# Expert tiles of an adaLN block: plain float32 weights as the stationary operand, from a ring that VectorE fills

## What was changed

The routed experts' w1 and w3 are kept as they are (w13_all), loaded in periods 2 and 3; nothing is split. In the expert stage VectorE copies the 128x512 weights of a tile's expert into a ring of four (w13_own), three tiles ahead, and for that it loads the expert numbers into its registers. TensorE takes the ring's weights in four pieces as the stationary operand against the transposed rows, so the hidden values come out transposed already: the two transposes back and VectorE's copy behind them are gone, and VectorE's product writes the operand of the last product. GpSimd's small operation ahead of each transfer stays; its wait for the rows is gone.

```diff
-AHEAD, BEHIND_T, BEHIND_D = 2, 2, 3
+AHEAD, COPIED, BEHIND_D = 2, 3, 2
...
-        w13_hi = sb("w13_hi", [P, NEXP, NC * 2 * P], F32R)
-        w13_lo = sb("w13_lo", [P, NEXP, NC * 2 * P], F32R)
+        w13_all = sb("w13_all", [P, NEXP, NC * 2 * P])
+        w13_own = sb("w13_own", [P, NEXP, NC * 2 * P])
...
-                    if b == 1 and v >= HD // 2:
-                        load_w13(NSH + v - HD // 2 + 2)
-                    if b == 2 and v % 4 == 3:
-                        load_w13(NSH + v // 4 + 6)
+                    if b in (2, 3) and v % 2:
+                        load_expert((b - 2) * HD // 2 + v // 2)
...
             def first(q, u):                                      # TensorE
                 j = q * U + u
-                e = experts[BEHIND_D + u + q % LOAD * U]
-                wait(pe, s_thi, j + 1)
-                wait(pe, s_tlo, j + 1)
-                wait(pe, s_tG, j - 1)
-                w = bass.ds(e * 2 * HID, 2 * HID)
-                pe.matmul(ff[u % 2][:, :], t_lo[:, u % RING, :], w_hi[:, w], start=True, stop=False)
-                pe.matmul(ff[u % 2][:, :], t_hi[:, u % RING, :], w_hi[:, w], start=False, stop=False)
-                pe.matmul(ff[u % 2][:, :], t_hi[:, u % RING, :], w_lo[:, w], start=False, stop=True).then_inc(s_tf1, 1)
-
-            def G_T(q, u):
-                j = q * U + u
-                wait(pe, s_tG, j + 1)
-                wait(pe, s_tGT, j - 1)
-                for c in range(NC):
-                    ins = pe.transpose(ff[2 + u % 2][:, c * P:(c + 1) * P], t_G[:, u % RING, c * P:(c + 1) * P], ident[:, :])
-                ins.then_inc(s_tGt, 1)
+                wait(pe, s_tw, j + 1)
+                wait(pe, s_trT, j + 1)
+                wait(pe, s_tGT, j - RING + 1)
+                for c in range(2 * NC):
+                    ins = pe.matmul(ff[u % RING][:, c * P:(c + 1) * P], w13_own[:, u % RING, c * P:(c + 1) * P], t_rows[:, u % RING, :],
+                                    start=True, stop=True)
+                ins.then_inc(s_tf1, 1)
...
-            def split_w13(a, b):                                  # ScalarE, called 8 times in periods 1 and 2
-                for e in range(a, b):
-                    act.wait_ge(s_w13_in[e % 2], 16 * ((e - NSH) // 2 + 1))
-                    act.activation(w13_hi[:, e - NSH, :], w13_in[:, e % 2, :], ACT.Copy).then_inc(s_w13_hi, 1)
...
-            def split_w13(a, b):                                  # GpSimd, called 8 times in periods 1 and 2
-                for e in range(a, b):
-                    pool.wait_ge(s_w13_hi, e - NSH + 1)
-                    pool.tensor_tensor(w13_lo[:, e - NSH, :], w13_in[:, e % 2, :], w13_hi[:, e - NSH, :].bitcast(F32), ALU.subtract) \
-                        .then_inc(s_w13_lo, 1)
...
                     wait(pool, s_tcar, j)                         # GpSimd, per tile
                     wait(pool, s_ty, j + 1)
-                    wait(pool, s_trow[u], 16 * q + 16)
                     pool.tensor_tensor(carrier[:, 3:4], keep[:, 0:1], keep[:, 0:1], ALU.mult).then_inc(s_tcar, 1)
...
+            def load_experts(a, z):                               # VectorE
+                numbers = nc.values_load_multi_w_load_instructions(
+                    tile_expert[0:1, bass.ds(BEHIND_D + a, z - a)], engines=(mybir.EngineType.DVE,), min_val=0,
...
+            def copy_w13(q, u):
                 j = q * U + u
-                wait(dve, s_thi, j + 1)
                 wait(dve, s_tf1, j - RING + 1)
-                dve.tensor_tensor(t_lo[:, u % RING, :], at[u % 2][:, 0:P], t_hi[:, u % RING, :].bitcast(F32), ALU.subtract) \
-                    .then_inc(s_tlo, 1)
+                dve.tensor_copy(w13_own[:, u % RING, :], experts_w13[:, bass.ds(expert_of[j] * 2 * HID, 2 * HID)]).then_inc(s_tw, 1)
 
             def gated(q, u):
                 j = q * U + u
                 wait(dve, s_tsilu, j + 1)
-                wait(dve, s_tGt, j - RING + 1)
-                dve.tensor_tensor(t_G[:, u % RING, :], ff[u % 2][:, HID:2 * HID], t_silu[:, u % 2, :], ALU.mult) \
-                    .then_inc(s_tG, 1)
-
-            def take_GT(q, u):
-                j = q * U + u
-                wait(dve, s_tGt, j + 1)
                 wait(dve, s_tf2, j - RING + 1)
-                dve.tensor_copy(t_GT[:, u % RING, :], ff[2 + u % 2][:, 0:HID]).then_inc(s_tGT, 1)
+                dve.tensor_tensor(t_GT[:, u % RING, :], ff[u % RING][:, HID:2 * HID], t_silu[:, u % 2, :], ALU.mult) \
+                    .then_inc(s_tGT, 1)
 
             def body(q, start, end):
+                if q and q % LOAD == 0:
+                    load_experts(q * U + COPIED, min((q + LOAD) * U + COPIED, TILES))
                 for u in range(size(q)):
-                    step(take_GT, q, u, -BEHIND_T, start, end)
                     gated(q, u)
-                    step(lo, q, u, AHEAD, start, end)
...
+                    step(copy_w13, q, u, COPIED, start, end)
```

More of the change, by code:

```diff
@@ L222, in build @@
         work = sb("work", [P, NFF * TB])
-        w13_in = work[:, (NFF - 2) * TB:].rearrange("p (e n) -> p e n", n=TB)
         G, silu, shared, h2T_even = parts(work, NF1 * TB, NC * TB, TB, TB)
@@ L248, in build @@
             parts(S[:, :, :].rearrange("p v n -> p (v n)"), U * ROW, U * P, 2 * HID), (ROW, P, HID)))
-        t_G = decay[:, :, :].rearrange("p a (r n) -> p (a r) n", n=HID)
         t_GT = qS[:, 0:2, :].rearrange("p a (r n) -> p (a r) n", n=HID)
-        t_hi, t_lo = (vs[:, n, :].bitcast(F32R).rearrange("p (r n) -> p r n", n=P) for n in range(2))
-        y_in = [(w13_hi, w13_lo)[b * 2 // NB][:, b * 2 % NB:b * 2 % NB + 2, :].bitcast(F32) for b in range(NB)]
+        t_rows = vs[:, 0, :].rearrange("p (r n) -> p r n", n=P)
+        y_in = [(w13_all, w13_own)[b * 2 // NB][:, b * 2 % NB:b * 2 % NB + 2, :] for b in range(NB)]
         y_rows = [a.rearrange("p k (t n) -> p k t n", n=P) for a in y_in]
@@ L270, in build @@
         x_sq_end, t_sq_end, mu_end = parts(obank, NSQ, NSQ, NT)
-        ld = {n: sem("ld_" + n) for n in ("consts", "mod", "attw", "x0", "x1", "x23", "xrest", "w13", "w2", "table")}
+        ld = {n: sem("ld_" + n) for n in ("consts", "mod", "attw", "x0", "x1", "x23", "xrest", "w13", "w2", "table", "experts")}
         s_set = sem("s_set")
@@ L283, in build @@
         s_ready = sem("s_ready")
-        s_w13_in = [sem(f"s_w13_in{n}") for n in range(2)]
-        s_w13_hi = sem("s_w13_hi")
-        s_w13_lo = sem("s_w13_lo")
         s_st1 = sem("s_st1")
@@ L354, in build @@
         s_tr = sem("s_tr")
-        s_thi = sem("s_thi")
-        s_tlo = sem("s_tlo")
+        s_trT = sem("s_trT")
+        s_tcar = sem("s_tcar")
+        s_tw = sem("s_tw")
         s_tf1 = sem("s_tf1")
         s_tsilu = sem("s_tsilu")
-        s_tG = sem("s_tG")
-        s_tGt = sem("s_tGt")
         s_tGT = sem("s_tGT")
@@ L363, in build @@
         s_ty = sem("s_ty")
-        s_tcar = sem("s_tcar")
         s_yin = [sem(f"s_yin{b}") for b in range(NB)]
@@ L465, in _ @@
                 sp.dma_start(xall[:, b * NT:(b + 1) * NT, :], x_tiles[b]).then_inc(ld["x23" if b < 4 else "xrest"], 16)
-            def load_first_experts():
-                for e in range(NSH, NSH + 2):
-                    sp.dma_start(w13_in[:, e % 2, :], w13T[:, e, :]).then_inc(s_w13_in[e % 2], 16)
             def load_tables():
@@ L497, in spread, with load_expert @@
                     .then_inc(s_vs[n % SPREAD], 16)
-            def load_w13(e):
-                sp.wait_ge(s_w13_lo, e - NSH - 1)
-                sp.dma_start(w13_in[:, e % 2, :], w13T[:, e, :]).then_inc(s_w13_in[e % 2], 16)
+            def load_expert(e):
+                sp.dma_start(w13_all[:, e, :], w13T[:, NSH + e, :]).then_inc(ld["experts"], 16)
             for b in range(NB):
@@ L506, in _ @@
                     spread(b, v)
-                    if b == 0 and v == HD - 1:
-                        load_first_experts()
                     if b == 1 and v == HD // 2 - 1:
@@ L549, in _ @@
             sp.wait_ge(s_store, 16 * (NB + 1))
-        LD = {"consts": 16, "mod": 16, "attw": 2 * 16, "x0": 16, "x1": 16, "x23": 2 * 16, "xrest": (NB - 4) * 16, "w13": 16, "w2": 16, "table": 3 * 16}
+        LD = {"consts": 16, "mod": 16, "attw": 2 * 16, "x0": 16, "x1": 16, "x23": 2 * 16, "xrest": (NB - 4) * 16, "w13": 16, "w2": 16, "table": 3 * 16, "experts": NEXP * 16}
         @block.tensor
@@ L912, in _ @@
             pe.wait_ge(s_hrow, NB)
-            pe.wait_ge(s_w13_lo, NEXP)
-            w_hi = w13_hi[:, :, :].rearrange("p e n -> p (e n)")
-            w_lo = w13_lo[:, :, :].rearrange("p e n -> p (e n)")
             w_2 = w2_sb[:, NSH:, :, :].rearrange("p e c n -> p (e c n)")
@@ L919, in rows_T @@
                 wait(pe, s_trow[u], 16 * q + 16)
-                wait(pe, s_thi, j - 1)
-                wait(pe, s_tlo, j - 1)
+                wait(pe, s_trT, j - 1)
                 pe.transpose(at[u % 2][:, 0:P], rows[:, u, 0:P], ident[:, :]).then_inc(s_tr, 1)
@@ L959, in body @@
```

(56 more changed lines are left out.)

## What the kernel has to compute

```python
def _ffn(x, w1, w2, w3):
    return silu(x @ w1.T) * (x @ w3.T) @ w2.T
logits = xf @ router_w.T + expert_bias
rw, sel = top_k(logits, 2)
combine = einsum('tk,tke->te', softmax(rw), one_hot(sel, 8))
def body(acc, ew):
    e1, e3, e2, cw = ew                      # w1, w3: 256x128, w2: 128x256
    return acc + cw[:, None] * _ffn(xf, e1, e2, e3), None
out = scan(body, 0, (w1, w3, w2, combine.T)) + shared
```

## Where the time went without the edit

| what | value |
|---|---|
| device time, median of 3 (lowest to highest) | 406.34 us (405.24 to 407.14) |
| the profiled execution | 403.3 us, span 401.4 us |
| TensorE products busy | 367.5 us, 92% of the span |
| VectorE, GpSimd, ScalarE busy | 304.5, 262.8, 197.4 us |
| granted TensorE clock, mean | 0.996 of full speed |
| expert stage, first product to last | about 261.9 to 373 us |
| VectorE in it, per tile: copy, product, lo part | 424, 414, 280 ns |
| ScalarE in it, per tile: SiLU, hi part, result | 383, 273, 277 ns |

### One profiled run, no edit

The page is one execution under the profiler, slowest core; times in us unless marked ns, Lnnn a source line. Parts: engine busy times, 40 slices in busy tenths (PEclk is TensorE's granted clock), DMA queues, the critical chain, the costliest instruction groups (busy, mean ns, idle before and its releaser), DMA issues.

```text
span 401.4 us, 8138 instructions
## 1 busy us (share of the span) xinstructions
PE 367.5 (92%) x2064; PEld 247.0 (62%) x2064; DVE 304.5 (76%) x867; ACT 197.4 (49%) x536; POOL 262.8 (65%) x354
## 2 busy tenths in 40 slices
PE   7879998889989999899799989889989998999795
PEld 3444533555738548466274648578878887887384
DVE  5999898999899899998998757156656665665545
ACT  3453447564584665636345352255545554554270
POOL 1253656768858948588588777538868886788430
PEclk9999999999999999999999999999999999999989
DMA  8765746634334434444330113123322332231395
GB/s 241 176 157 120 251 137 158 169 89 106 100 91 101 122 92 113 99 100 113 85 85 22 48 47 87 47 66 95 94 81 80 90 91 77 82 97 55 116 369 170
DMA packets 35886, 45.33 MB, mean 113 GB/s; under 512 B 5370, under 2 KB 22658, under 8 KB 35698
## 3 DMA queue, kind: packets, MB, share of 16 engines
q1 hardware_dynamic: 31522, 35.92, 33.7%
q0 software_dynamic: 4320, 8.89, 6.8%
HBM read 17.03 MB, written 12.03 MB: 72 GB/s over the span
## 4 chain that ended last, share of the span: by engine, by line
PE 42%; DVE 4%; issue 2%; DMA 2%; ACT 1%; POOL 0%; DVEq 0%; SPq 0%; ACTq 0%
PE ff L756 5%; PE ff L931 4%; PE ff L932 4%; PE ff L933 4%; PE ff L940 4%; PE ybank L950 4%; PE obank L950 4%; PE ff L981 2%; PE ff L776 2%; PE at L922 2%; PE obank L776 2%; PE at L558 1%; PE ff L558 1%; DMA w_hi<-y_dram 1%; PE ybank L707 1%
## 5 line engine op out<-in xcount | busy, mean ns | idle before, releaser
L1298 POOL TENSOR_TENSOR qS<-S,qT 128x512 f32<-128x512 f32 x56 | 71.8, 1283 | 43.7 <-DVE S L1621 22.3
L1490 POOL DMA_INDIRECT y_dram<-S x71 | 70.8, 997 | 18.1 <-issue 16.3
L1320 POOL DMA_INDIRECT h_dram<-h,target_i x56 | 56.5, 1010 | 15.2 <-issue 15.2
L1869 DVE COPY qS<-ff 128x256 f32<-128x256 f32 x71 | 30.1, 424 | 41.3 <-PE ff L940 41.3
L1255 ACT ACTIVATE S<-ff 128x256 f32<-128x256 f32 x71 | 27.2, 383 | 35.1 <-PE ff L933 35.1
L1608 DVE TENSOR_TENSOR at<-vs,obank 128x512 f32<-128x512 f32 x64 | 43.6, 683 | 0.3
L611 PE MATMUL ff<-hT,watt 128*128 128x512 f32 x76 | 40.4, 616 | 3.2 <-ACT decay L1021 2.2
L1621 DVE TENSOR_TENSOR_SCAN S<-decay,S,at 128x512 f32<-128x512 f32 x32 | 40.8, 1274 | 0.6
L1621 DVE TENSOR_TENSOR_SCAN S<-decay,at 128x512 f32<-128x512 f32 x32 | 38.8, 1214 | 0.7
L931 PE MATMUL ff<-w_hi,vs 128*128 x71 | 34.2, 481 | 4.7 <-issue 3.2
L1111 ACT ACTIVATE work<-ff 128x512 f32<-128x512 f32 x32 | 19.0, 594 | 33.8 <-PE ff L756 33.8
(11 more groups left out here) (258 smaller groups left out, 816.9 us busy)
## 6 DMA issues: line engine op xcount, KB each, us to landing
vs<-vT SPq DMA_DIRECT2D x64, 256.0 KB, 3.0
S<-h_dram SPq DMA_DIRECT2D x71, 64.5 KB, 1.9
xall<-in_x SPq DMA_DIRECT2D x8, 256.0 KB, 5.4
work<-in_w13T SPq DMA_DIRECT2D x8, 256.0 KB, 3.0
w_hi<-y_dram SPq DMA_DIRECT2D x4, 512.0 KB, 5.1
w_lo<-y_dram SPq DMA_DIRECT2D x4, 512.0 KB, 8.5
out<-xall SPq DMA_DIRECT2D x7, 256.0 KB, 2.6
w_sb<-in_w2T SPq DMA_DIRECT2D x1, 1280.0 KB, 7.2
```

What stands on the lines that cost most here:

```text
L1298: pool.tensor_tensor(qS[:, v, :], S[:, v, :], qT[:, b % 2, :], ALU.mult).then_inc(s_qS, 1)
L1320: pool.indirect_dma_start(out=h_dram[:, :], out_offset=bass.IndirectOffsetOnAxis(ap=target_i[:, b % 2, k, t:t + 1], axis=0), in_=token_row ...
L1490: pool.indirect_dma_start(out=y_dram[:, :], out_offset=bass.IndirectOffsetOnAxis(ap=rows[:, u, P:P + 1].bitcast(I32), axis=0), in_=y_sb[:, ...
```

## A guess before measuring

The prediction took TensorE (1.49 us per tile) and GpSimd (1.47) to pace the expert stage together. Copy disturbance of +7 us, less 3 gained, gave 410 us, range 401 to 424; slower 0.55.

## Measured

New time over old: 1.0087, so slower.

The changed kernel takes 409.35 us (median of 20 executions, 405.95 to 413.86), the kernel before 405.56 us in the executions beside it; the ratio is 1.0087, 95% interval 1.0062 to 1.0111. It is slower by 0.9%. The profiled execution took 411.55 us, its span is 409.7 us.

A forecast was written before the change was run, and what follows sets the result against it.

The forecast's parts named there:

- a VectorE copy that disturbs GpSimd: Expert stage: copy mostly fits into GpSimd's 0.25 us of issue, leaving about 0.1 us per tile, +7 us; 48 at worst.
- The forecast's way to the other side: Expert stage: copy and GpSimd do not disturb each other, lost wait gives 0.04 us per tile, 402.5 us; faster 0.27.
- What is added: Expert stage: one 128x512 VectorE copy per tile, at most 0.683 us; VectorE then needs 1.10 us, not the bound.
- GpSimd was said to need 1.47 us per tile: Expert stage: GpSimd's chain of 1.47 us per tile stays, losing only one wait, so little of TensorE's gain is collected.
- The gain of 1 to 3 us: Expert stage: of up to 9 us less on TensorE over 71 tiles, only 1 to 3 us can be collected.
- TensorE was to come to 1.36 us per tile: Expert stage: eight instructions of 0.112 us replace split products (0.80) and two transposes (0.22): 1.36 from 1.49 us per tile.
- The start of the stage: Start of the expert stage: loses one VectorE step, about 0.3 us less.
- The splits taken out of the attention stage: Attention stage: removed splits stood beside a VectorE that is nearly always busy; 0 to 1 us gained.

## Looking back

### Why the prediction was right in the time and wrong in the cause

The forecast was slower, 410 us, within 401 to 424; 409.35 us was measured. But the reason it gave for the loss, a VectorE copy that disturbs GpSimd by 0.1 us per tile, 7 us in all, accounts for about 1 us. That the time came out near 410 us is luck: a cost that the forecast did not have stood in for one that it had too large. The main cause is that VectorE loads the tiles' expert numbers into its registers in three blocks: 27, 24 and 20 numbers take 6.27, 5.67 and 4.63 us, and at the second of them it stands idle for 4.96 us. With one number loaded in place of 71 and everything else kept, the kernel took 403.43 us, ratio 0.991 to the kernel before. With each number loaded right before its copy it took 402.99 us, ratio 0.991 too. With the three blocks added to the old kernel and nothing else but a tiny copy per tile that uses the numbers, it took 412.88 us, ratio 1.016. The forecast's way to the other side, no mutual disturbance of copy and GpSimd and 402.5 us, is where the kernel lands once the blocks are gone.

Where these microseconds lie can be read from the traces. Start is the time from the first product behind VectorE's last step in the stage ahead (256.66 us before, 263.24 after) to the first product of the expert stage; stage is from there to the first load of the finished results.

| kernel | start, us | stage, us | ratio to before |
|---|---|---|---|
| before | 5.22 | 115.76 | 1 |
| changed | 6.30 | 115.40 | 1.0087 |
| changed, one number | 4.79 | 112.13 | 0.9909 |
| changed, single loads | 4.78 | 112.13 | 0.9911 |
| changed, copy of two columns | 6.30 | 114.29 | 1.0055 |
| changed, no copies and no later blocks | 6.30 | 111.08 | 0.9926 |
| before, blocks of loads added | 6.15 | 119.96 | 1.0164 |

Without the blocks the changed kernel is 1.5 us earlier at the start and 3.3 us shorter in the stage, 4.8 us in all. The 3.3 us are two long steps of TensorE, 3.59 and 2.58 us from one tile's first product to the next, where a tile takes 1.45. The ratios differ by 1.8%, some 7 us, but their intervals leave 4.6 to 9.7 us; the traces account for the lower part of it.

Nor do the two columns place the whole loss. Against the kernel before they add up to 0.7 us more (121.70 and 120.98 us), and the ratio of 1.0087 stands for 3.5 us. The other 2.8 us (1.8 to 3.8 by the interval, with one trace of each kernel) lie ahead of the stage or behind it, and their cause stays open. The granted clock is a rival for them that no run tests: its mean over the executions was 0.978 in the changed kernel, and 0.986 and 0.984 in two sets of the kernel before. It does not explain away the blocks: with one number it was 0.983, with single loads 0.981, and both kernels are faster than the one before.

Point by point:

- What is added was said to be the copy alone, on a VectorE that is not the bound. This is the step that failed. By busy time it was right (0.42 and 0.42 to 0.63 us per tile out of 1.45). It left out the register loads, which the diff shows and which no busy row counts. The kernel before had the same kind of load on TensorE: 27 numbers in 2.47 us, and it shows. At both later loads TensorE's first products stand 3.3 us apart in place of 1.48 (timeline of the kernel before, below), so a price was to be had, though VectorE pays 2.5 times as much per number.

```profile
294.67 0.48 PE L931 MATMUL ff<-w_hi,vs 128*128 x1
...
297.98 0.49 PE L931 MATMUL ff<-w_hi,vs 128*128 x1 [1.59 <-issue]
```

- The copy was to leave about 0.1 us per tile on GpSimd, 7 us in all. Mis-sized. The tile takes 1.45 us after and 1.475 before, a gain of 1.8 us in 71 tiles. In the steady part a copy starts 0.41 us before a transfer ends, and it is the copy that waits: it takes 0.63 us, against 0.42 us with no transfer beside it; the transfer stays at 0.99. A copy of two columns shows the wait alone, 0.38 against 0.16 us. VectorE had time for that wait. GpSimd pays by its small operation, which grew from 0.20 to 0.25 us on average, and to 0.28 us where it starts 0.18 us into a copy. That matters only behind the step of 2.9 us between two transfers that puts GpSimd behind in both kernels: with whole copies it needs 1.41 to 1.45 us per tile there and stays behind to the end of the stage, with two columns 1.38 us. With the copy cut to two columns the stage is 1.1 us shorter, and without copies it is 1.1 us shorter than with one number and all copies: about 1 us for the copy, in place of the 7 forecast. The Trainium skill, "SBUF — State Buffer", section "Who interferes with whom", says that of a VectorE copy in a two-port mode and a GpSimd operation the one that issues first keeps the shared ports and the other blocks; the copy that waits behind a transfer agrees with that, and so does the small operation of 0.28 us behind a copy. A copy that started 0.16 us ahead of a transfer's end took 0.42 us and shows no wait.
- GpSimd was said to need 1.47 us per tile, so that little of TensorE's gain could be collected. The number was that of a GpSimd paced by the tiles ahead of it. When it worked off a backlog in the kernel before it took 1.38 us. That little of TensorE's gain per tile is collected held for another reason, the next point. The gain of 1 to 3 us was too small all the same: without the blocks start and stage are 4.1 us shorter than before. Some 2.4 us of that come from a term that the forecast did not have: TensorE's own two later loads of expert numbers (26 in place of 27) cost 1.8 us each before and 0.6 us each after (two steps of 1.99 and 1.52 us in place of 1.45). Why they cost less is not shown.
- TensorE was to come to 1.36 us per tile. Too low by 0.09. The eight instructions of 0.112 were right (0.89 in the chain), with 0.11 for the transpose of the rows and 0.45 for the last product: 1.45 us. The sum had subtracted the old first products as 0.80, and taken the rest from starts that lie closer together than the work, 0.36 for the last product in place of 0.45.
- The start of the stage was to be 0.3 us shorter. It took 1.1 us more, because of the first block; with single loads it takes 0.4 us less than before, so without the blocks this step was right.
- The splits taken out of the attention stage were given 0 to 1 us. Not separated. The time at which that stage ends moves with the execution, 256.7 to 263.0 us in three traces of the old stage and 260.3 to 265.4 us in five of the new. No gain shows, and a loss, up to the 2.8 us that are not placed, isn't excluded.

### What to carry to other kernels

An engine that takes over an operation with a looked-up address takes over the lookup too: count its register loads, price them per number on that engine, and look for where they stand. They are in no busy sum, but they stop the engine; a block longer than the buffers ahead of the next engine reaches the end, while the same loads spread one per tile go into the engine's idle time. To learn an engine's own pace read it where it has a backlog, not where another engine paces it.

### What the runs showed of the hardware

- A register load of many numbers costs by the number, and differently by engine: 0.232 us on VectorE (6.27 us for 27), 0.090 us on TensorE (2.335 us for 26). A load of one took 0.30 us on VectorE and 0.28 us on SyncE (medians; the longest took 0.55 and 0.54 us). The Trainium skill, "Runtime: NRT & Kernel Launch", section "Instruction fetch mechanics", states about 200 ns per register for a TENSOR_LOAD; VectorE's 0.232 us is close to it, TensorE's 0.090 us is less than half.
- 71 single loads (21.6 us in sum) cost less of the kernel's time than 3 blocks (16.6 us).
- A float32 copy of 128x512 within SBUF took 0.42 us alone, less than the 0.683 us of a product of the same size, and 0.63 us when it started 0.41 us before the end of a GpSimd transfer, which kept its 0.99 us.
- Numbers that nothing uses are not loaded: two experiments lost loads that way, and only the trace told.
